# An attention and feed-forward kernel: when GpSimd fills constants, how far the max pass runs ahead, and where results are copied

**Profiler page.** The page is one execution under the profiler, slowest core; times in us unless marked ns, Lnnn a source line. Parts: engine busy times, 40 slices in busy tenths (PEclk is TensorE's granted clock), DMA queues, the critical chain, the costliest instruction groups (busy, mean ns, idle before and its releaser), DMA issues. The chain is left out here.

```text
span 1851.8 us, 39674 instructions
## 1 busy us (share of the span) xinstructions
PE 1671.3 (90%) x16319; PEld 628.7 (34%) x16319; DVE 1504.1 (81%) x1769; ACT 1375.9 (74%) x2659; POOL 325.4 (18%) x371
## 2 busy tenths in 40 slices
PE   4999989999999999999999999999999999877773
PEld 2555433333333332332333233323233322225552
DVE  5676769999999989898989898988889894107876
ACT  2333349898888988897988888878788889864443
POOL 5333301111111010101011111101011101023443
PEclk9999979999999999999999999989899999988886
DMA  2443310101111111111010101111011110404672
GB/s 81 153 143 118 97 52 16 46 19 43 32 31 32 38 38 31 31 31 45 17 46 16 46 17 45 31 31 31 30 32 31 31 31 20 150 19 127 192 204 69
DMA packets 102476, 106.13 MB, mean 57 GB/s; under 512 B 19092, under 2 KB 85912, under 8 KB 102296
## 3 DMA queue, kind: packets, MB, share of 16 engines
q1 hardware_dynamic: 102296, 103.60, 18.6%
HBM read 60.56 MB, written 42.47 MB: 56 GB/s over the span
## 5 line engine op out<-in xcount | busy, mean ns | idle before, releaser
L971 ACT ACTIVATE prob<-psum 128x512 f32<-128x512 f32 (+1 forms) x2304 | 1193.2, 572 | 177.4 <-PE psum L875 142.9
L394 DVE TENSOR_REDUCE pmax<-psum 128x2 f32<-128x1024 f32 (+1 forms) x960 | 1102.5, 1214 | 91.3 <-PE psum L302 57.0
L895 PE MATMUL psum<-prob,V 128*32 128x256 f32 x8704 | 710.6, 399 | 11.5 <-ACT ust L956 10.7
L875 PE MATMUL psum<-Q,K 50*128 50x512 f16 (+3 forms) x2560 | 441.6, 356 | 48.6 <-ACT prob L971 41.5
L988 POOL TENSOR_SCALAR_AFFINE_SELECT prob<-prob 128x512 f32<-128x512 f32 x256 | 159.3, 634 | 1266.1 <-ACT prob L971 1265.3
L302 PE MATMUL psum<-K,Q 48*128 48x512 f16 x1536 | 301.6, 393 | 17.1 <-DMA K<-k_parts 10.1
L895 PEld LDWEIGHTS psum<-prob,V 128*32 128x32 f32 x8704 | 173.6, 109 | 306.0 <-issue 209.9
L875 PEld LDWEIGHTS psum<-Q,K 50*128 50x128 f16 x2560 | 118.8, 94 | 291.8 <-ACT prob L971 258.7
L302 PEld LDWEIGHTS psum<-K,Q 48*128 48x128 f16 x1536 | 72.9, 93 | 290.1 <-DVE pmax L394 162.3
L394 DVE TENSOR_REDUCE pblk<-psum 128x8 f32<-128x1024 f32 x128 | 153.7, 1217 | 6.2 <-PE psum L321 3.9
L321 PE MATMUL psum<-K,Q 48*128 48x512 f16 (+3 forms) x1024 | 127.0, 300 | 0.0
(11 more groups left out here) (105 smaller groups left out, 726.5 us busy)
## 6 DMA issues: line engine op xcount, KB each, us to landing
f_x<-in_L_attn_x SPq DMA_DIRECT2D x32, 512.0 KB, 3.7
unnormalised<-ust SPq DMA_DIRECT2D x64, 256.0 KB, 3.1
q_parts<-part SPq DMA_DIRECT2D x64, 128.0 KB
k_parts<-part SPq DMA_DIRECT2D x64, 128.0 KB
Q<-q_parts SPq DMA_DIRECT2D x128, 64.0 KB, 2.4
K<-k_parts SPq DMA_DIRECT2D x128, 64.0 KB, 2.0
f_us<-unnormalised SPq DMA_DIRECT2D x32, 256.0 KB
f_rs<-inverse_sums SPq DMA_DIRECT2D x32, 256.0 KB
```

The costliest lines, as they stand in the source:

```text
L394: nc.vector.tensor_reduce(to, of, axis=AX.X, op=ALU.max).then_inc(M.mx_free, 1)
L875: m = nc.tensor.matmul(PS[:, SB + (i + half) % RING, at:at + n], K[it % 2][rows, pair, kb * P:(kb + 1) * P], Q[it % 2][rows, pair, (c + 1) ...
L895: m = nc.tensor.matmul(PS[32 * h:32 * h + 32, UB, to:to + n], V[:, it // NG * NT + kb, col:col + 32], prob[(it * NSTEP + k) % PRING][:, h, ...
L971: nc.scalar.activation(prob[g % PRING][:, h, 0:n], PS[:, SB + i % RING, 0:n], ACT.Exp, scale=by).then_inc(exp_done, 1)
```

**Old kernel.**

| | before |
|---|---|
| time, median of 3 runs (lowest to highest) | 1859.13 us (1856.15 to 1862.32) |
| the profiled execution's own time | 1853.69 us |
| its span in the profile | 1851.8 us |
| busy over the span: TensorE, VectorE, ScalarE, GpSimd | 90%, 81%, 74%, 18% |
| busy in 50 to 250 us (projections): TensorE, VectorE, ScalarE | 195.5, 138.4, 66.1 us |
| busy in 400 to 500 us (attention): TensorE, VectorE, ScalarE | 97.4, 96.4, 89.7 us |
| busy in 1455 to 1540 us (attention, 85 us): the same | 79.6, 77.9, 74.5 us |
| busy in 1540 to 1625 us (attention, max pass ended at 1549 us): the same | 72.9, 15.0, 76.3 us |

**Computes.**

```python
x = L0_attn_x                                    # (4, 2048, 256) f32
def attention(x):                                # 16 heads of 16, causal
    q, k, v = split_heads(x @ Wq), split_heads(x @ Wk), split_heads(x @ Wv)
    scores = einsum('bhqd,bhkd->bhqk', q, k) * 16 ** -0.5
    weights = softmax(where(causal, scores, -inf))
    return merge_heads(einsum('bhqk,bhkd->bhqd', weights, v)) @ Wo + bo
def ffn(h):                                      # int8 product with scales
    lhs_scale = absmax(h, row) / 127;  rhs_scale = absmax(rhs, column) / 127
    return (int8(h / lhs_scale) @ int8(rhs / rhs_scale)) * lhs_scale * rhs_scale
x = x + attention(layernorm(x))
x = x + ffn(layernorm(x))
```

**Patch.** Five things are done. GpSimd's fills of constant rows in K and V stand behind the normalisation of the first two chunks of x (which VectorE does) and the scaling of Wq and Wk; those of the second K buffer stand behind the normalisation of chunk 2. The max pass of iteration 0 ends one chunk earlier, in chunk 14 of the projections, and the first twelve turns of iteration 1 stand in the rest of chunk 14 and in chunk 15. The plan for the attention starts with those twelve done and with the maxima's rows taken as having arrived, and it lets no turn be issued more than twelve ahead of an even spread over the iterations. ScalarE copies a finished result between the two pairs of exponentials of a step, where it did so behind the second pair. An exponential on a small table is put behind the last `take_xT` in the projections.

```diff
--- before.py
+++ after.py
@@ -104,8 +104,11 @@
 
 
 TURNS, TAIL = order_of_turns()
+
+BEGUN = TAIL[0] + 1 + 12
 SLOTS = 4
 RING = 3
+LEAD = 12
 ENDS = [k for k in range(NSTEP) if k + 1 == NSTEP or STEPS[k + 1][0] != STEPS[k][0]]
 VALUES = [value_blocks(k) for k in range(NSTEP)]
 
@@ -114,9 +117,11 @@
 
 
 
+
+
     hop, land, mask, rows, block, change = 0.12, 0.27, 0.85, 6.0, 0.145, 0.093
-    n = TAIL[0] + 1
-    tail_at, staged, exp_at, val_at, turn_at = {0: 0.0}, {}, {}, {}, [0.0] * n
+    n = BEGUN
+    tail_at, staged, exp_at, val_at, turn_at = {0: -rows}, {}, {}, {}, [0.0] * n
     act = vec = pe = 0.0
     after_values = True
     upto = {}
@@ -133,6 +138,8 @@
     def issue_turns(limit):
         nonlocal pe, vec, n, after_values
         while n < len(TURNS):
+            if limit is not None and n > most:
+                return
             free = turn_free()
             if free is None or (limit is not None and max(pe, free) > max(pe, limit)):
                 return
@@ -150,6 +157,7 @@
 
     for g in range(ITS * NSTEP + LAG):
         it, k = divmod(g, NSTEP)
+        most = (it + sum(WIDE[:k]) / sum(WIDE)) * (TAIL[1] - TAIL[0]) + TAIL[0] + LEAD
         if it < ITS and it not in tail_at:
             issue_turns(None)
         for slot in range(SLOTS):
@@ -170,6 +178,9 @@
                 pe = max(pe, ready) + wide * 4 / 2400 + block + (0.0 if after_values else change)
                 val_at[v] = pe
                 after_values = True
+                if v % NSTEP in ENDS:
+                    act = max(act, pe + land) + 0.52
+                    staged[v // NSTEP, ENDS.index(v % NSTEP)] = act
                 continue
             if it == ITS:
                 continue
@@ -182,10 +193,6 @@
             for h in (slot, slot + 1):
                 act = max(act, pe + land, val_at[g - PRING] + land if g >= PRING else 0.0) + WIDE[k] / 1200 + 0.1
                 exp_at[g, h] = act
-        done = g - LAG
-        if done >= 0 and done % NSTEP in ENDS:
-            act = max(act, val_at[done] + land) + 0.52
-            staged[done // NSTEP, ENDS.index(done % NSTEP)] = act
     assert n == len(TURNS)
     return upto
 
@@ -482,6 +489,7 @@
         ones2 = sb("ones2", [2, P])
         wpow = sb("wpow", [P, 2])
         winv = sb("winv_qk", [P, 2])
+        table = sb("table", [P, 1])
 
         w_in = sem("w_in")
         x_in = [sem(f"x_in{s}") for s in range(2)]
@@ -509,18 +517,22 @@
         QK = 2 * KC
 
 
-        PLACES, FIRST = 6, 2
-        places = (NC - 1 - FIRST) * PLACES
+        PLACES, FIRST, COMBINE = 6, 2, NC - 2
         block = ctx.enter_context(nc.Block())
 
         def turns_at(n, place):
 
+
+            def share(first, last, at, places):
+                return range(first + at * (last - first) // places, first + (at + 1) * (last - first) // places)
+
             at = (n - FIRST) * PLACES + place
-            if at < 0:
-                return range(0)
-            if at >= places:
-                return range(0)
-            return range(at * TAIL[0] // places, (at + 1) * TAIL[0] // places)
+            before = (COMBINE - FIRST) * PLACES
+            if 0 <= at < before:
+                return share(0, TAIL[0], at, before)
+            if at >= before + 3:
+                return share(TAIL[0] + 1, BEGUN, at - before - 3, (NC - COMBINE) * PLACES - 3)
+            return range(0)
 
         @block.sync
         def _(sp):
@@ -544,7 +556,7 @@
                             heads = slice(b * H + o * (P // DH), b * H + (o + 1) * (P // DH))
                             sp.dma_start(qk_d[i][heads, p, :, c * CH:(c + 1) * CH],
                                          part[s][p][:, i * KC + o, :]).then_inc(stored[s], 16)
-                    if n == NC - 1 and i == 0:
+                    if n == COMBINE and i == 0:
                         max_rows(sp, A.Q, M, 0)
                 if n < NCH:
                     if n == 0:
@@ -553,7 +565,7 @@
                     load_attention(sp, A, qk_d, 0, n)
                 elif n < 2 * NCH:
                     if n == NCH:
-                        sp.wait_ge(fixed, 4)
+                        sp.wait_ge(fixed, 6)
                     load_attention(sp, A, qk_d, 1, 2 * NCH - 1 - n)
 
         @block.gpsimd
@@ -573,15 +585,20 @@
                                                 rstd[s][:, t:t + 1], ALU.subtract, ALU.mult)
                 i.then_inc(xn_ready, 1)
 
+
+            pool.wait_ge(w_scaled, 2)
+            pool.wait_ge(xn_ready, 2)
             constant_rows(A.K[0])
             pool.wait_ge(fixed, 2)
-            constant_rows(A.K[1])
-            pool.wait_ge(fixed, 4)
             nc.gpsimd.memset(A.V[:, :, H * VS:VW], 0.0).then_inc(fixed, 1)
             nc.gpsimd.memset(A.V[:, :, 0:H * VS].rearrange("p k (h e) -> p k h e", e=VS)[:, :, :, DH], 1.0
                              ).then_inc(fixed, 1)
+            pool.wait_ge(fixed, 4)
+            normalise(2)
+            pool.wait_ge(xn_ready, 3)
+            constant_rows(A.K[1])
             pool.wait_ge(fixed, 6)
-            for n in range(2, NC):
+            for n in range(3, NC):
                 normalise(n)
 
         @block.vector
@@ -625,9 +642,9 @@
             def turns(n, place):
                 for i in turns_at(n, place):
                     max_turn_on_dve(nc, dve, i, PS, M)
-                if n == NC - 1 and place == 0:
+                if n == COMBINE and place == 0:
                     combine_maxima(nc, dve, 0, M)
-                if n == NC - 1 and place == 2:
+                if n == COMBINE and place == 2:
                     take_maxima(nc, dve, 0, PS, M)
 
             def scale_weights():
@@ -715,6 +732,9 @@
                     nc.scalar.copy(part[s][0][:, j], PS[:, j, :]).then_inc(hi_ready, 1)
                 if n + 1 < NC:
                     take_xT(n + 1)
+                else:
+
+                    nc.scalar.activation(table[:], eps[:], ACT.Exp)
                 for j in range(KC):
                     if j == 1 and n + 2 < NC:
                         root(n + 2)
@@ -918,7 +938,7 @@
                                          start=True, stop=True)
                 i.then_inc(wpe, 1)
 
-            issued = TAIL[0] + 1
+            issued = BEGUN
             for it in range(ITS):
                 if it + 1 == ITS:
                     pe.wait_ge(mx_free, len(TURNS))
@@ -963,17 +983,18 @@
 
                     if g == 0:
                         act.wait_ge(A.stored[0], NC // 2 * A.STORES)
-                    if g == PRING - 1:
+                    if g == PRING - 2:
                         act.wait_ge(A.stored[1], NC // 2 * A.STORES)
                     for h in range(G):
+
+                        if h == 2 and k - LAG in ENDS:
+                            take(it, ENDS.index(k - LAG))
+                        if h == 2 and k == LAG - 1 and it >= 1:
+                            take(it - 1, NCH - 1)
                         i = it * NS + G * k + h
                         act.wait_ge(s_ready, i + 1)
                         nc.scalar.activation(prob[g % PRING][:, h, 0:n], PS[:, SB + i % RING, 0:n],
                                              ACT.Exp, scale=by).then_inc(exp_done, 1)
-                    if k - LAG in ENDS:
-                        take(it, ENDS.index(k - LAG))
-                    if k == LAG - 1 and it >= 1:
-                        take(it - 1, NCH - 1)
             take(ITS - 1, NCH - 1)
 
         @block.gpsimd
@@ -1034,9 +1055,8 @@
                 nc.vector.tensor_copy(F.wsc[:], PS[:, MB + 1, D:2 * D]).then_inc(wt, 1)
                 dve.wait_ge(wt, 9)
 
-            for n, (it, kind) in enumerate(TURNS):
-                if it == 0:
-                    continue
+            for n in range(BEGUN, len(TURNS)):
+                it = TURNS[n][0]
                 if it >= 2 and n == (TAIL[it] + TAIL[it - 1]) // 2:
                     invert(it - 2)
                 max_turn_on_dve(nc, dve, n, PS, M)
```

**Forecast.** It took TensorE to fill the projections (195.5 of 200 us) and TensorE and VectorE to be above 90% busy in the attention. Sum: -8 - 6 - 1 - 1 + 5 - 4 - 6 = -21 us, so 1838 us, range 1822 to 1851.

**After the run.** Run time went down by 2.5%.

The changed kernel took 1809.08 us (median of 4 runs, 1804.59 to 1821.9), the kernel before 1860.2 us (4 runs, 1856.15 to 1862.32). The ratio is 0.9753, with a 95% interval of 0.9708 to 0.9798: faster by 51 us, 2.5%. A trace is of a single execution (1853.69 us before, 1804.59 us after), so its parts add up to that time and not to the median.

The account below looks back on a forecast made before the run.

Parts of the forecast that it names:

- The fills: Start: with GpSimd's fills behind it, VectorE's first normalisation takes 1.38 us instead of 9.47 us, and the projections follow: -8.1 us.
- The change of phase: Projections to attention: scores come first as the maxima are already in Q, about -6 us; table load moved, -1.3 us.
- The twelve turns in the projections: End of the projections: twelve max turns enter phases that TensorE fills; with masks about +5 us.
- the maxima's DMAs: End of the projection block: these DMAs leave chunk 15, so the block ends about 1 us sooner.
- The attention: Attention phase: -4 us for twelve turns fewer and -6 us for earlier result copies; the bound counted as nothing.
- The step that failed: Attention: holding the max pass at twelve ahead counts as nothing; ScalarE was busy 76.3 us without turns, 74.5 us with.
- The copies: Attention: copying results two exponentials sooner ends most of TensorE's waits, 32.1 us by weight loads, 10.7 by products: -6 us.
- Twelve turns fewer in the attention: Attention, TensorE and VectorE both above 90% busy: rid of the twelve turns moved to the projections, about -4 us.
- The way to the other side: Attention: evenly spread turns make each iteration 1.5 us longer, losing 22 us, time 1860 us; chance of slower 0.03.

**Why the prediction was wrong.**

The direction was right. At the start the gains of the fills and of the change of phase were sized well, and the cost of the twelve turns was put too low; in the attention the step on the bound was wrong and that on the copies had the wrong reason.

**The main cause.** In the kernel before, the max pass ran so far ahead that its turns reached chunks of K that were still loading. TensorE waited for them, half clock followed some of these waits, and the plan placed the turns in clumps. The bound ends this and so do the moved copies, each alone: with the bound alone the kernel before took 1821.8 us (-39 us), with the copies alone 1808.0 us (-52 us), and with the whole change 1809.1 us (-51 us).

**The fills.** It was said that VectorE's first normalisation takes 9.47 us only because GpSimd fills K beside it, and 1.38 us without, and that the projections hang on it: -8.1 us. Measured: 1.38 us, and TensorE's first projection products start at 17.9 us instead of 25.9 us. Right. In the trace of before the four instructions of the normalisation ended at 12.84, 16.44, 20.04 and 21.07 us, each 0.15 us behind the end of one of GpSimd's fills, while VectorE's statistics beside the same fills took 1.41 us for four, as without them (1.40 us). The Trainium skill, "SBUF — State Buffer", section "SBUF: two separate sides", says that for some of VectorE's operations VectorE and GpSimd share a pair of ports under an exclusive lock, held for a whole instruction, while the other blocks fully. The trace agrees in both: the normalisation waits out whole fills, and the statistics do not.

**The change of phase.** -6 us for scores that come first and -1.3 us for the table: from TensorE's first instruction to the first exponential passed 7.92 us before (250.66 to 258.58) and 0.53 us after, -7.4 us. Right.

**The twelve turns in the projections.** They were put at +5 us, less 1 us for the maxima's DMAs. The 8 us won at the start were gone when the last projection product ended (247.82 us before, 247.94 us after), so the turns and the waits that came with them cost about 8 us; the gap from there to the attention's first instruction shrank from 2.84 to 0.93 us, -1.9 us. Net that is +6 us instead of +4 us. Together the first exponential comes 9.2 us sooner, where -11 us were forecast. That trace is the best of five: in the other four kernels with the same start the first exponential came at 250.5 to 253.9 us, 5 to 8 us sooner than before.

**The attention.** Here -10 us were forecast and -38.4 us measured. This is the part that failed.

- *The step that failed: "holding the max pass at twelve ahead I count as nothing".* It rested on one comparison, ScalarE's busy time with and without turns, which tells of the mean pace and not of what stops TensorE. With the bound alone the kernel before took 39 us less. What the bound took away is seen in the waits view of before between 300 and 1500 us: TensorE waited 11 times, 10.1 us, for chunks of K on their way, and VectorE waited 77.3 us for the turns' scores (the view's two main rows), up to 4.0 us at once; after, TensorE had no wait for K, and VectorE waited 57.4 us, at most 2.2 us at once.
- *What shows the cause.* With one number of the plan changed, so that a chunk counts as loaded 3 us later, and no bound, the kernel before had no wait for K and took 1830.0 us, 30 us less. With the plan kept to the turn and only the copies moved in ScalarE's order, the waits for K fell from 10.1 to 2.1 us, half clock from 37.5 to 10.2 us and the attention from 1393.5 to 1369.4 us. And with the bound taken out of the changed kernel and the number of the plan changed, it took 1801.4 us, below the changed kernel: with the bound an undisturbed iteration takes 84.9 us, without it 83.7 us. So it is not the even spread as such that gains.
- *Why 10 us of waits are worth over 30 us.* Half clock is the first part. Five times a wait for K of 0.90 to 1.24 us was followed within 3 us by half clock, 1.2 GHz, for 3.4 to 10.2 us, 37.5 us in all; those five iterations took 88.9 to 92.1 us, together 23.7 us above their neighbours' 85.7 us. Half of 37.5 us is 18.8 us, which is the most that half clock can have cost (an estimate from these figures); the rest is the waits themselves. In after there is no half clock in that stretch. The Trainium skill, "TensorE: Matmul & The Clock Gate", section "HAM oscillation — how this bites in real kernels", describes a kernel whose waits for DMA send TensorE back to the lower clock again and again; the trace agrees in kind. But not every wait does so: another of 1.24 us, at 1296.1 us, had none behind it, and what decides was not found.
- *The other part is the places of the turns.* Iterations of before with no wait for K at all took 85.7 us, where after takes 84.9 us: VectorE stood idle up to 2.55 us at once in them, because the plan holds turns back until it takes a chunk as loaded. With the plan kept and the copies moved in order alone they still took 85.8 us; with the plan's number changed, 84.4 us. By the trace with the plan kept, waits for K and the half clock behind them account for about 24 of the attention's 38.4 us; the division of the other 14 us between the places and what was left of the waits is open.
- *The copies.* It was said that TensorE's waits for result copies (32.1 us by its weight loads) would end and bring -6 us. They ended, down to 0.7 us, but brought nothing in the changed kernel: with the copies put back it took 1807.7 us against 1809.1 us, with iterations of 84.9 us in both. In the kernel before the same edit alone, in ScalarE's order and the plan, brought -52 us, and in the order alone -20 us. A copy two exponentials sooner lets the next chunk's load start sooner (in iteration 6 the first chunk of K had landed 4.4 us into the iteration instead of 5.5 us), so the waits for K fell; and the plan made with it settled at twelve turns ahead where it had settled at fifteen, and the rest of the waits went. The forecast mechanism may hold where neither bound nor waits for K set the pace: with twelve turns ahead in both, undisturbed iterations took 83.8 us with the copies moved and 84.4 us without. The plans of these two kernels differ a little, so this was not shown by itself.
- *Twelve turns fewer in the attention, -4 us.* Not measured by itself. Iterations 14 and 15, where the lack shows at the end, took 2.0 and 2.5 us less than before, but half clock is in that as well.

**The way to the other side.** It was feared that an even spread would make each iteration 1.5 us longer. There is such a cost against a plan without bound and without waits, 1.1 us an iteration with the copies moved and about 0.5 us with them as before (84.9 against 84.4 us), but the kernel before was not that plan.

So the parts do not add: bound and copies are two ways to end one loss, about 39 and 52 us alone, and together with the start 51 us. With both taken out and only the start kept, the time was 1855.3 us, not clearly different from before.

**What to carry to other kernels.**

Where one engine's fixed order interleaves work that runs ahead, look in the trace for what it runs into: a wait for a buffer of an earlier iteration, even of 1 us, stops all that stands behind it and can bring half clock on top. It can be ended by a margin in the plan for the load (here 3 us) or by a bound on how far ahead the work may be, and which is cheaper has to be tried: with the copies moved the margin gave 1801.4 us and the bound 1809.1 us, in the kernel before the margin gave 1830.0 us and the bound 1821.8 us. And before two edits are priced one by one, ask whether they end the same loss: taken out singly from the finished kernel, one of them looked worth 12 us, not clear of the noise, and the other nothing.

**What was not expected of the hardware.**

Waits of TensorE of about 1 us were followed by half clock for 3.4 to 10.2 us while its products filled about 95% of the time around them. It was so behind waits for a DMA (five times in the kernel before) and behind waits for ScalarE of 1.08 us (four of fourteen in the changed kernel without bound and with later chunks). In the kernel before, each of the five waits had a second one, of 0.65 to 0.67 us for ScalarE, 1.5 to 1.7 us behind it, and the wait of 1.24 us that no half clock followed had none; but 0.97 us and then 0.89 us, in the changed kernel without the bound, were followed by half clock once and not another time. In the kernel before with later chunks it came four times behind two shorter waits in a row, 0.69 and 0.32 us; in the changed kernel, with waits of at most 0.71 us, no such stretch was seen from 300 to 1500 us. What tells the cases apart is open. An iteration with 3.4 us of half clock took 1.3 to 1.6 us more than its neighbours (85.0 to 85.3 us against 83.7 us).
